# Indirect row transfers of a mixture-of-experts layer, issued in pairs behind the shared expert's activations

**Profiler page.** The page is one execution under the profiler, slowest core; times in us unless marked ns, Lnnn a source line. Parts: engine busy times, 40 slices in busy tenths (PEclk is TensorE's granted clock), DMA queues, the critical chain, the costliest instruction groups (busy, mean ns, idle before and its releaser), DMA issues.

```text
span 755.5 us, 15906 instructions
## 1 busy us (share of the span) xinstructions
PE 719.0 (95%) x5594; PEld 589.5 (78%) x5594; DVE 530.6 (70%) x1266; ACT 446.3 (59%) x1203; POOL 194.8 (26%) x317
## 2 busy tenths in 40 slices
PE   9999999999998995999999999989999999899998
PEld 8567777777776874899999996756776667789988
DVE  3788788788676320487777866748788897798754
ACT  3676667766757411577777754577888788121231
POOL 4132220322000062011100107644555437311000
PEclk9999999999999997999999999999999999999999
DMA  5322333422110576377765524430000000000001
GB/s 167 103 81 61 79 96 114 117 82 79 41 43 11 167 237 209 129 235 263 238 211 194 204 85 125 130 128 1 2 3 2 2 2 1 1 1 1 1 7 43
DMA packets 43537, 69.81 MB, mean 92 GB/s; under 512 B 6611, under 2 KB 35036, under 8 KB 43204
## 3 DMA queue, kind: packets, MB, share of 16 engines
q1 hardware_dynamic: 41924, 65.14, 27.7%
q0 software_dynamic: 1536, 3.67, 1.6%
HBM read 52.56 MB, written 8.26 MB: 80 GB/s over the span
## 4 chain that ended last, share of the span: by engine, by line
PE 78%; DVE 9%; ACT 5%; issue 4%; DMA 2%; another core or an unknown queue 2%; SPq 1%; POOL 0%; ACTq 0%; DVEq 0%; POOLq 0%
PE ps L1528 11%; PE ps L1796 10%; PE ps L1813 8%; PE ps L2015 7%; PE ps L1590 5%; PE ps L1593 5%; PE ps L1897 4%; PE ps L1632 3%; PE ps L1841 3%; PE ps L1720 3%; PE ps L1652 3%; PE ps L1851 3%; PE ps L2050 2%; PE ps L1603 2%
## 5 line engine op out<-in xcount | busy, mean ns | idle before, releaser
L1528 PE MATMUL ps<-ident,arena 112*122 112x112 f32 (+5 forms) x584 | 81.6, 274 | 5.9 <-ACT rt L862 3.8
L1528 PEld LDWEIGHTS ps<-ident,arena 112*122 112x122 f32 (+5 forms) x584 | 63.5, 154 | 29.5 <-issue 14.7
L1032 DVE TENSOR_REDUCE negmax<-ps 112x1 f32<-112x375 f32 x128 | 61.2, 541 | 31.0 <-PE ps L1897 30.9
L818 ACT ACTIVATE arena_r<-ps,bt 128x128 fp32r<-128x128 f32 x168 | 70.0, 418 | 17.8 <-PE ps L1796 17.8
L1796 PE MATMUL ps<-OT,arena 128*128 128x128 f32 x672 | 78.5, 275 | 0.6 <-issue 0.6
L2015 PE MATMUL ps<-arena_r 128*112 128x384 f32 x384 | 75.8, 345 | 1.9 <-DVE acc L1317 1.0
L1796 PEld LDWEIGHTS ps<-OT,arena 128*128 128x128 f32 x672 | 76.7, 192 | 0.9 <-issue 0.8
L819 ACT ACTIVATE OT<-ps,bt 128x128 f32<-128x128 f32 x168 | 71.1, 425 | 0.0
L2015 PEld LDWEIGHTS ps<-arena_r 128*112 128x112 f32 x384 | 63.8, 175 | 4.0 <-DVE arena L1450 1.2
L1027 DVE TENSOR_REDUCE negmax<-ps 112x1 f32<-112x487 f32 x64 | 39.5, 658 | 22.7 <-PE ps L1632 22.7
L677 ACT ACTIVATE arena<-ps,negmax 112x487 f32<-112x487 f32 x64 | 42.8, 672 | 16.1 <-DVE negmax L1027 16.1
(11 more groups left out here) (312 smaller groups left out, 1704.4 us busy)
## 6 DMA issues: line engine op xcount, KB each, us to landing
arena<-in_up_w SPq DMA_DIRECT2D x21, 1024.0 KB, 4.9
arena<-in_down_w SPq DMA_DIRECT2D x8, 1024.0 KB
arena<-arena SPq DMA_DIRECT2D x128, 60.9 KB, 2.0
arena<-in_wqkv SPq DMA_DIRECT2D x1, 3072.0 KB, 10.1
arena<-in_ctx SPq DMA_DIRECT2D x8, 375.0 KB
slot_rows<-acc SPq DMA_DIRECT2D x6, 448.0 KB, 3.5
OT<-slot_rows SPq DMA_DIRECT2D x21, 128.0 KB, 3.0
slot_out<-yo SPq DMA_DIRECT2D x21, 128.0 KB, 2.7
```

The costliest lines, as they stand in the source:

```text
L818: act.activation(he_hi[:, i % 2, m, :], src, ACT.Gelu, bias=bt[:, i % 3, m:m + 1])
L1032: dve.tensor_reduce(negmax[0:TQ, h % 4:h % 4 + 1], ps[0:TQ, S_BANKS[h % 4], 0:TK], AX, ALU.max, negate=True)\
L1528: return pe.transpose(dst, src, ident[0:k, 0:k])
```

**Old kernel.**

- time, median of 3 (lowest to highest): 749.33 us (747.06 to 749.74)
- span of the profiled execution (its own time): 755.5 us
- TensorE busy: 719.0 us (95%)
- ScalarE, VectorE, GpSimd busy: 59%, 70%, 26%
- chain of waits, TensorE's share: 78%
- granted TensorE clock, mean: 0.993
- one undisturbed step of the shared expert (activations start at 299.78, 302.72, 305.68 us): 2.95 us
- the slot numbers are ready; first row transfer issued: 266.8 us; 267.67 us

**Task.**

```python
xf = x.reshape(-1, h)                                   # layer-normed rows, 896 x 256
scores = jax.nn.sigmoid(xf @ gate_w + bias)
top_scores, top_idx = jax.lax.top_k(scores, K)          # K = 2 of E = 8
top_scores = top_scores / (jnp.sum(top_scores, axis=-1, keepdims=True) + 1e-06)
w = jnp.zeros((T, E), dtype=xf.dtype).at[jnp.arange(T)[:, None], top_idx].add(top_scores)
up = jnp.einsum('th,ehi->tei', xf, up_w) + up_b         # I = 1024
hact = jax.nn.gelu(up, approximate=False)
eo = jnp.einsum('tei,eih->teh', hact, down_w) + down_b
combined = jnp.einsum('teh,te->th', eo * 0.1, w)
shared = (jax.nn.gelu(xf @ sw_up + sb_up, approximate=False) @ sw_down + sb_down) * 0.1
out = (shared + combined).reshape(b, s, h)
out = out / (jnp.max(jnp.abs(out), axis=-1, keepdims=True) + 1e-06)
```

**Modification.** Before every second row transfer GpSimd now waits for a count of the shared expert's activations: the first pair for 6, the second for 7, and so on to 13 for the eighth. On TensorE the transposes of the first two tiles, with their waits, come after the down product of step 14 and no longer before it. Nothing else is changed.

```diff
@@ -492,6 +492,8 @@
             pool.wait_ge(s_idx, 1)
             for k in range(2):
                 for b in range(B):
+                    if b % 2 == 0:
+                        pool.wait_ge(s_gelu, 6 + (k * B + b) // 2)
                     pool.indirect_dma_start(
                         out=xs, out_offset=bass.IndirectOffsetOnAxis(ap=sloti[:, k * B + b:k * B + b + 1], axis=0),
                         in_=xn[:, b, :], in_offset=None).then_inc(s_scat, 16)
@@ -1769,12 +1771,12 @@
 
             for u in range(3, 2 * FM):
                 sh_up(u)
+                sh_down(u - 1)
                 if u == 2 * FM - 1:
                     pe.wait_ge(s_idx, 1)
                     pe.wait_ge(s_wte, 2)
                     e_rows(0)
                     e_rows(1)
-                sh_down(u - 1)
                 if u == 5:
                     pe.wait_ge(s_rz, B)
                     ranks()
```

**Effect.** The edit hardly moved the run time (-0.37%).

The kernel after the change takes 745.48 us (median of 20, 743.98 to 751.49), beside 748.87 us before (median of 20, 745.60 to 751.23): a ratio of 0.9963, 95% interval 0.9949 to 0.9977. A second comparison gave 745.83 against 748.75 us, 0.9954 (0.9932 to 0.9975). So about 3 us are saved (3.4 by the medians, 2.8 by the ratio), and the forecast was near 8.

The account below looks back on a forecast made before the run. TensorE, busy for 95% of the span, was taken to set the end. The terms, -10 us, plus 2 to 3 given back, minus about 0.5, came near -8 us: 741.5 us forecast, between 737 and 749.5.

Parts of the forecast that it names:

- 8.59 us gap of TensorE: Shared expert, TensorE waiting for ScalarE's eleventh activation: pausing the row transfers cuts it to about 1 us, saving 7.5 us.
- the low clock behind it: TensorE's step after the wait in the shared expert, run at clock 0.50: about 2.5 us saved.
- Code loading: ScalarE before the eleventh activation: its next instructions held up behind the row transfers, going on 2.7 us after the last issue.
- the first ten: Row transfers during the shared expert: issued nearly as before, up to 279.16 plus 0.94; the eleventh waits for the eleventh activation.
- The last six: Row transfers during the shared expert: end later relative to the work, about 293.5 us instead of 290.
- late rows: First tile's load before the transposes: there at an estimated 300 us, needed at about 297, giving back 2 to 3 us.
- The term that was mis-sized: Down step now ahead of the first tiles' transposes on TensorE: hidden, counted as about 0.5 us saved.

**Why the prediction was wrong on the size.**

The kernel got 3.4 us faster by the medians (ratio 0.9963, interval 0.9949 to 0.9977) where near 8 us were forecast. The time, 745.48 us, lies in the range that was given (737 to 749.5 us), but that is luck: the gain came another way than forecast.

**The main cause of the measured gain** is the move of the first two tiles' transposes behind the down product of step 14, the last but one of the shared expert's 16 steps. Before, TensorE stood still for 2.32 us ahead of them, since the first sorted rows had not landed, with a ready down product behind them in its queue. With the move alone, and the transfers back to back as before, the kernel took 745.75 us beside 748.75 before (0.9956); with both edits it took 745.83 (0.9954) on the same chip. The whole gain is there without the pacing of the row transfers (two at a time, behind activations), as far as runs with intervals of some 0.2% can tell.

**The gain has two parts.** One is the wait itself: from the last activation of the shared expert to the first up product of the routed experts it took 8.00 us before and 5.94 us with the move alone, 2.06 us less, both at full clock. The other is TensorE's clock. With the pacing alone the wait was 1.91 us, and the granted clock then stood at its lower level (0.50, 1.2 GHz) for some 3.4 us; that stretch to the first up product took 9.25 us. Over all executions the mean clock rose from 0.9963 to 0.9990, and one step of 0.0023 went with some 1.75 us, so this part is estimated at 2.1 us. The two together, 4.1 us, are somewhat more than the 3.4 us measured; among executions at full clock alone the kernel after was 1.69 us faster (745.13 beside 746.82 us), less than the 2.06 us of the two traces. Where the wait was filled with matmuls whose results nothing reads, the mean clock was 0.9995, beside 0.9969 before on the same chip, though nothing else was touched; that points at the wait as the place where the clock is lost. The fall doesn't follow every such wait: in a second trace of the kernel before it didn't come after 2.32 us.

The Trainium skill, "TensorE: Matmul & The Clock Gate", section "HAM oscillation — how this bites in real kernels", describes waits for a DMA that let the engine's clock drop, so that the next tile starts cold. The trace with the pacing alone agrees in kind, with 0.50 behind 1.91 us of waiting, a shorter wait than those described there; the second trace of the kernel before does not, with 1.00 behind 2.32 us.

**The step that failed: a gap in one profiled execution was taken for the kernel's usual behaviour.** The forecast put 7.5 us on an 8.59 us gap of TensorE, and another 2.5 us on the low clock behind it. Profiled again, the same kernel had no such gap: the eleventh activation started at 278.75 us and not at 290.29, and the span was 745.5 us and not 755.5. So the pacing, which was to remove the gap, had nothing to remove in such executions. The sign was in the numbers before: the timed executions lay between 747.06 and 749.74 us, and a span of 755.5 us fits none of them.

**Code loading as the reason for the gap fell too.** The forecast read the gap as ScalarE's next instructions held up behind the row transfers. No packet of an instruction queue moved between 276.5 and 290.2 us, and SyncE, which waited for the same up product as ScalarE, went on at the same moment, 290.29 us. What held that signal back for 11 us in that execution stays open. The row transfers ran through the gap, but in the other traces of transfers sent back to back they ran the same way without one. That trace also lacks many of its semaphore records (53 of 257 for the row transfers, where every other trace has all), so the taking of the profile isn't ruled out as the cause.

**Of what was forecast for the transfers**, the first ten went nearly as before: the tenth was issued at 278.71 us, and at 279.16 before. The last six were to end 3.5 us later relative to the work; the last one was issued 19.86 us after the first, against 18.95 in the second trace of before, so 0.9 us later. The 2 to 3 us that were to be given back by late rows did not come: the load of the first rows was issued at 293.00 us, against 292.19 in the second trace of before, and TensorE waited 0.24 us for it.

**The term that was mis-sized** is the down product that now runs in front of the transposes and hides their wait, put at 0.5 us. In the profiled execution it looked worth little, since the gap had given the rows time to land (0.16 us of waiting). It is worth 2.06 us by the traces, and the clock on top.

**What stays open:** which waits the remaining low-clock stretches lie behind. In one execution with the move alone, and in the profiled one with the filler, one lay at 240 us, after a gap of 1.7 us that all the traces have. By the mean clock each execution lost on average 1.2 such stretches fewer after the change, though it removes one wait, and only one trace shows a stretch behind that wait. Open too is whether the pacing has any effect of its own: alone it gave 0.9980 (0.9965 to 0.9996), on top of the move none is seen. Of the 13.3 us between the two profiled spans about 1.5 us lie behind the routed experts, where the first gather started 2.17 us after the last store was issued. It was 2.05 us in the other trace with both edits, and 3.4 to 4.1 in the six traces of other kernels, so the traces set both edits apart. The times don't: the move alone, with 4.13 us there in its trace, has the same median as both edits, so this is not counted as a gain of the change.

**What to carry to other kernels.**

Before a gap in a trace is priced, its span is held against the timed executions; a span above all of them shows something that most executions don't have, and a second profile costs less than a wrong story. Where an engine has ready work queued behind work that waits for a DMA, the ready work belongs ahead: moving the transposes behind one down product gave the whole gain that was measured, and the pacing added nothing that was seen. A short wait of TensorE can cost more than its length, by the clock behind it, and the mean granted clock of many executions shows that share better than one trace.

**What the runs showed of the hardware.**

The mean clock of the executions falls into steps of 0.0023, 1.6 to 1.9 us each in the kernel before, whose executions average 746.8 us on the highest step and 752.1 us on the lowest.

A row transfer's record ends long before its rows are known to be there: in the second trace of the kernel before the last one ended at 286.83 us, and SyncE, which waits for all 16, issued its load of the sorted rows at 292.19. The Trainium skill, "Perfetto Trace Analysis", section "DMA Instruction — SWDGE (GPSIMD)", says that such a record ends with the writing of descriptors and not with the data. The trace agrees that the end of the record is not that of the data, with 5.4 us between the two; the writing of descriptors itself is not seen in it.
